# Attention passes of a graph network: batches of 16 steps in place of 32, and what moves with them

**Profile.** One profiled execution on the slowest core, in us unless ns is written; L12 is line 12 of the kernel. 1 busy time (PEld: TensorE's weight loads), 2 busy tenths in 40 slices (PEclk: granted clock), 3 DMA queues, 4 the chain that ended last, 5 costly groups with the idle time before them and its releaser, 6 DMA issues.

```text
span 4355.7 us, 53110 instructions
## 1 busy us (share of the span) xinstructions
PE 2466.4 (57%) x12670; PEld 2033.9 (47%) x12670; DVE 2121.5 (49%) x5069; ACT 2098.1 (48%) x4649; POOL 2743.1 (63%) x2818
## 2 busy tenths in 40 slices
PE   5777784455443444534444755557444437777774
PEld 4666543344432444423333555555333336555553
DVE  5888854456563555640000222221000039999998
ACT  2888853244332334343333544432434417777773
POOL 4777704777717777537777377771777746666661
PEclk9999996555565555555555877778555559999997
DMA  5555503333313333212221233331222123333331
GB/s 180 154 160 160 160 15 72 77 84 85 80 37 82 80 79 81 55 42 53 53 53 52 79 106 105 106 105 29 53 53 53 53 61 100 97 96 97 97 97 34
DMA packets 303591, 360.55 MB, mean 83 GB/s; under 512 B 71579, under 2 KB 244560, under 8 KB 303024
## 3 DMA queue, kind: packets, MB, share of 16 engines
q0 software_dynamic: 102496, 236.78, 21.2%
q1 hardware_dynamic: 198198, 116.08, 10.1%
q10 hardware_dynamic: 2684, 5.18, 0.4%
HBM read 340.45 MB, written 17.32 MB: 82 GB/s over the span
## 4 chain that ended last, share of the span: by engine, by line
POOL 40%; issue 21%; DVE 20%; PE 12%; DVEq 3%; DMA 3%; ACT 1%; ACTq 0%; SPq 0%
POOL big L532 26%; POOL big L545 14%; DVE big L1292 5%; PE ps L664 4%; DVE h_sb L1320 2%; DVE w_run L1595 2%; PE ps L588 2%; PE ps L602 1%; DVE ps L1312 1%; DVE big L1615 1%; DMA big<-table_gat,src_idx 1%; PE ps L775 1%; PE ps L869 1%; DMA big<-table_sage,src_block 1%; PE ps L800 1%
## 5 line engine op out<-in xcount | busy, mean ns | idle before, releaser
L532 POOL DMA_INDIRECT big<-table_sage,src_block x1173 | 1108.5, 945 | 592.9 <-issue 353.4
L545 POOL DMA_INDIRECT big<-table_gat,src_idx x832 | 785.9, 945 | 490.5 <-issue 245.3
L1292 DVE TENSOR_TENSOR big<-big,ps 128x257 f32 (+3 forms) x1664 | 584.9, 352 | 172.9 <-issue 21.5
L518 POOL DMA_INDIRECT rows<-table_pool,src_idx x416 | 477.1, 1147 | 266.2 <-PE ps L801 120.9
L532 POOL DMA_INDIRECT big<-table_mlp,src_block x391 | 370.9, 949 | 171.4 <-issue 117.4
L1060 ACT ACTIVATE rows<-iota,dst_rel 128x128 f32<-128x128 f32 x768 | 243.6, 387 | 264.7 <-PE ps L869 174.5
L869 PE MATMUL ps<-big,rows 128*128 x864 | 196.9, 401 | 261.2 <-DMA big<-table_sage,src_block 259.6
L1292 DVE TENSOR_TENSOR y_sb<-y_sb,ps 128x128 f32 x416 | 119.3, 287 | 418.8 <-PE ps L874 373.9
L869 PEld LDWEIGHTS ps<-big,rows 128*128 128x128 f32 x864 | 170.1, 293 | 287.2 <-issue 287.1
L664 PE MATMUL ps<-w_sb,ea_sb 128*128 128x256 f32 x832 | 208.7, 394 | 127.0 <-DVE h_sb L1320 112.8
L1075 ACT ACTIVATE chain<-chain 4x4 f32<-4x4 f32 (+1 forms) x24 | 7.1, 295 | 532.0 <-DVE y_sb L1506 532.0
(11 more groups left out here) (300 smaller groups left out, 6478.4 us busy)
## 6 DMA issues: line engine op xcount, KB each, us to landing
ea_sb<-in_ea_blocks SPq DMA_DIRECT2D x832, 64.0 KB
ea_sb<-rel_rows SPq DMA_DIRECT2D x208, 128.0 KB
big<-table_sage,src_block POOLq DMA_INDIRECT x1173, 2.5
big<-table_gat,src_idx POOLq DMA_INDIRECT x832
big<-neg_rows SPq DMA_DIRECT2D x104, 128.0 KB
rows<-table_pool,src_idx POOLq DMA_INDIRECT x416
big<-table_mlp,src_block POOLq DMA_INDIRECT x391, 2.8
w_sb<-in_wpack ACTq DMA_DIRECT2D x1, 2374.0 KB, 13.7
```

What stands on the lines that cost most here:

```text
L518: pool.indirect_dma_start(to[g % 2][:, j, 0:ROW[k]], None, table[k], bass.IndirectOffsetOnAxis(src_idx[:, step:step + 1], 0)).then_inc(loa ...
L532: pool.indirect_dma_start(ring[:, (block + RING_FIRST[k]) % (n * G), :], None, table[k], bass.IndirectOffsetOnAxis(src_block[:, block:bloc ...
L545: pool.indirect_dma_start(ring[:, step % GAT_RING, :], None, table[k], bass.IndirectOffsetOnAxis(src_idx[:, step:step + 1], 0))\
L1292: dve.tensor_tensor(to, to, bank_of(j), ALU.add).then_inc(accumulated, 1)
```

**Starting point.**

| | before |
|---|---|
| median of three executions | 4358.38 us (4355.31 to 4358.39) |
| the profiled execution | 4357.57 us, its span 4355.7 us |
| gathers of both attention passes (L545) | 832, busy 945 ns each, first at 699.4 us, last at 1819.1 us |
| VectorE's marking of a group (L1450), first pass | 104, median 343 ns |
| busy over the span: TensorE, VectorE, ScalarE, GpSimd | 57%, 49%, 48%, 63% |
| the chain that ended last, largest shares | GpSimd 40%, issue 21%, VectorE 20%, TensorE 12% |
| granted TensorE clock within the passes | 0.52 to 0.55 of full speed |

**Reference program.**

```python
def _gat_conv(x, src, dst, W, att_src, att_dst, bias, heads, out_c):
    h = (x @ W).reshape(n, heads, out_c)
    a_src = jnp.einsum('nhc,hc->nh', h, att_src)
    a_dst = jnp.einsum('nhc,hc->nh', h, att_dst)
    e = jax.nn.leaky_relu(a_src[src] + a_dst[dst], NEG_SLOPE)
    m = jax.ops.segment_max(e, dst, num_segments=n)
    p = jnp.exp(e - m[dst])
    denom = jax.ops.segment_sum(p, dst, num_segments=n)
    alpha = p / (denom[dst] + 1e-16)
    msg = h[src] * alpha[:, :, None]
    out = jax.ops.segment_sum(msg, dst, num_segments=n)
    return out.reshape(n, heads * out_c) + bias
...
h = jax.nn.elu(_gat_conv(h, src, dst, W1, att_src1, att_dst1, b1, HEADS, out_c))
out = _gat_conv(h, src, dst, W2, att_src2, att_dst2, b2, 1, HID)
```

**Patch.** BATCH goes from 8 groups to 4. A batch has 16 steps, so the turned matrix has 64 rows for four heads instead of 128, and there are 26 batches in a pass in place of 13. The four stages of the chain now fill every slot: each slot holds one stage of one batch. Groups are weighed 8 slots past their own in place of 12 and added 10 past in place of 14. ScalarE marks nodes (MARK) 2 slots past instead of 6. The ring stays 96 steps, now six batches with a semaphore each.

```diff
-BATCH = 8
+BATCH = 4
 NK = NG // BATCH
 STEPS = BATCH * G
-GAT_RING = 3 * STEPS
+GAT_RING = 6 * STEPS
 GAT_RING_AT = NT * (D + 2 * HEADS)
-WEIGH, ADD, MARK = BATCH + 4, BATCH + 6, 6
-assert NG % BATCH == 0 and HEADS * STEPS == P
+WEIGH, ADD, MARK = BATCH + 4, BATCH + 6, BATCH - 2
+assert NG % BATCH == 0 and HEADS * STEPS <= P
...
-        batch_gathered = [sem(f"batch_gathered{q}") for q in range(3)]
+        batch_gathered = [sem(f"batch_gathered{q}") for q in range(GAT_RING // STEPS)]
...
-                            .then_inc(batch_gathered[g // BATCH % 3], 16)
+                            .then_inc(batch_gathered[g // BATCH % (GAT_RING // STEPS)], 16)
...
-            dve.tensor_reduce(step_of_row, ident[:, :].rearrange("p (h s) -> p s h", h=HEADS), AX_X, ALU.add)
-            dve.tensor_reduce(head_of_row, ident[:, :].rearrange("p (h s) -> p h s", h=HEADS), AX_X, ALU.add)
+            dve.tensor_reduce(step_of_row, ident[:, 0:HEADS * STEPS].rearrange("p (h s) -> p s h", h=HEADS), AX_X, ALU.add)
+            dve.tensor_reduce(head_of_row, ident[:, 0:HEADS * STEPS].rearrange("p (h s) -> p h s", h=HEADS), AX_X, ALU.add)
...
-                    loads = sum(1 for p in GAT for y in range(NK) if (GAT[p][0], y) <= (n, x) and y % 3 == x % 3)
-                    dve.wait_ge(batch_gathered[x % 3], 16 * STEPS * loads)
-                    of_src = ring[:, x % 3 * STEPS:(x % 3 + 1) * STEPS, D:D + heads]
+                    place = x % (GAT_RING // STEPS)
+                    loads = sum(1 for p in GAT for y in range(place, NK, GAT_RING // STEPS) if (GAT[p][0], y) <= (n, x))
+                    dve.wait_ge(batch_gathered[place], 16 * STEPS * loads)
+                    of_src = ring[:, place * STEPS:(place + 1) * STEPS, D:D + heads]
```

**After the run.** Slower: a run takes 0.52% more time than it did.

The changed kernel took 4377.65 us (median of 8, 4373.79 to 4385.31), the kernel before 4355.9 us (median of 8, 4353.49 to 4358.39) beside it. The ratio is 1.0052, 95% interval 1.0041 to 1.0063: slower by half a per cent, where 4339 us was forecast.

A forecast was written before the change was run, and what follows sets the result against it. GpSimd's gathers were taken to bound both attention passes still, VectorE needing 19.3 us a batch against 20.0. Two tails shorter by 9.6 us each sum to 19 us less: 4339 us, range 4333 to 4350.

The forecast's parts named there:

- GpSimd's pace bounded the passes before: Both attention passes: GpSimd starts a gather every 1.25 us, 40.0 us for 32 steps; VectorE waits 13.1 us a batch.
- what the tail would give: After each pass's last gather: VectorE's slots fall from 14 to 10, 2 x 9.6 = 19 us less.
- the stall and its size: VectorE waiting for a destination row issued behind SyncE's eight masks: up to 4.9 us a batch.
- the work of the chain's four slots: VectorE's four stage slots, now in every 16-step batch: 25.2 - 10.8 = 14.4 us, against 20.0 us for 16 gathers.
- Its four plain slots: VectorE's plain slots in a batch before the change: 2.36 plus 0.34 us for marking each, 10.8 us for four.
- the rule of the rival: Slower if the first pass's stall exceeds 6.5 us: VectorE's batch takes 21 us, about 4365 us in all; chance 0.05.
- The limit of 20.0 us for a batch: Time of 16 gathers on GpSimd; VectorE's 19.3 us a batch was put just under it, so GpSimd still bounds.

**Why the prediction was wrong.**

**The forecast in short.** GpSimd would go on bounding the attention passes; each tail would lose four plain slots, 9.6 us; VectorE would need at most 19.3 us for a batch of 16 steps (14.4 us of work and 4.9 us of stall) against 20.0 us of gathers. 4339 us, at most 4350.

**Main cause of the outcome.** In the first attention pass VectorE needed 22.2 us for each batch of 16 steps (mean of 20), while GpSimd gathers one in 20.0 us. Of one measured batch of 22.5 us, 17.8 us were work and small waits and 4.7 us a wait for a destination row. SyncE issues that row behind eight mask DMAs, and these had to wait until find_maxima of the batch two back was done: with batches of four slots that is the very slot at whose end the row is needed. With three mask buffers in place of two the row was no longer late, VectorE's batch fell to 17.1 us of work and the kernel to 4344.52 us, 0.46% under the kernel before (ratio 0.9954, 0.9937 to 0.997), where the change as made was 0.52% above the kernel before that ran beside it. The same deeper buffers in the kernel before changed nothing (ratio 1.0, 0.9991 to 1.001).

**Right: GpSimd's pace bounded the passes before.** One gather starts every 1.25 us; VectorE stood waiting for gathered rows in every batch of 32 steps.

**Right: what the tail would give.** From the first logits after the last gather to the end of the pass was 37.4 us and 36.7 us in the two passes before (1220.78 to 1258.14 us and 1822.03 to 1858.72 us). With the stall taken away by the third mask buffer these are 28.5 and 27.9 us (1222.36 to 1250.84 us and 1815.99 to 1843.84 us). That is 17.7 us together, forecast 19. (The 9.6 us for each tail had been added up from 9.45 and 0.3 us, which make 9.75; the difference is small.) The changed kernel has these shorter tails too; in its second pass, where one head needs two masks and the stall was 2.0 us a batch (45.4 us in 23 waits, 1360 to 1818 us), VectorE still waited 1.9 us a batch for gathered rows and the gain came through: this pass was 8.5 us shorter than before.

**Right: the stall and its size.** Forecast up to 4.9 us, measured 4.9 us in the mean of 20 batches. The batch read line by line had 4.7 us: 3.6 us of mask issues, 3.5 us from the row's issue to its use, less 2.4 us of adding and weighing that ran meanwhile. With two mask DMAs in place of eight the stall at the same place was 2.5 us, and the kernel took 4345.29 us, 0.44% under the kernel before beside it.

**Wrong: the work of the chain's four slots, put at 14.4 us.** This term decided the sign. It came from the mean of VectorE's waits over 13 batches: 40.0 us less 13.1 us less 1.7 us, so 25.2 us a batch. Two of these means were taken over the wrong stretch. The wait for gathers held a longest one of 21.7 us near the start of the pass; the other ten between 760 and 1205 us were 12.0 us in the mean. These are the waits of that stretch in the kernel before, and VectorE's timeline over one batch, which waited 11.7 us:

```profile
DVE y_sb L1466 <- DMA big<-table_gat,src_idx: 141.8, 11, 21.7
DVE big L1450 <- DMA ea_sb<-rel_rows: 0.8, 2, 0.7
```

```profile
1060.53 0.38 DVE L1466 TENSOR_TENSOR y_sb<-big,y_sb 128x128 f32<-128x128 f32 x1 [11.72 <-DMA big<-table_gat,src_idx]
...
1076.84 0.34 DVE L1450 TENSOR_SCALAR big<-ea_sb,part 128x512 bf16<-128x512 bf16 x1
...
1087.38 0.35 DVE L1450 TENSOR_SCALAR big<-ea_sb,part 128x512 bf16<-128x512 bf16 x1
...
1087.95 0.56 DVE L1461 TENSOR_REDUCE y_sb<-ps 128x128 f32<-128x384 f32 x1
```

And of the 22.5 us of waits for destination rows all but 0.8 us lay outside 760 to 1205 us, 21.6 us of them before 760 us. A steady batch of the kernel before therefore cost VectorE 1088.5 - 1060.5 = 28.0 us where the forecast had 25.2 us. Its four plain slots took 1087.4 - 1076.8 = 10.5 us (forecast 10.8), and the four slots with a stage 17.5 us. With 17.5 in place of 14.4 the same sum gives 17.5 + 4.9 = 22.4 us against 20.0, so slower; 22.2 us was measured.

**What the rule of the rival was worth.** The forecast named a turn: slower if the stall were above 6.5 us. The stall stayed at 4.9 us and the kernel was slower all the same, so this sign failed: it watched the stall, while of the 5.6 us of room that the forecast left beside 14.4 us of work 3.1 us were already taken by work. The limit of 20.0 us for a batch was in the right place. That it is the sum that counts, and not the kind of it, the run with extra work shows: three mask buffers, no stall, 4.1 us more of scans a batch, so 21.25 us, and 4376.21 us, 0.29% above the kernel before beside it (ratio 1.0029, 1.0019 to 1.004).

**Where the 22 us come from.** These lines are the logits of the last batch of the first pass: in the kernel before, in the changed kernel, and with the third mask buffer.

```profile
1220.78 0.38 DVE L1466 TENSOR_TENSOR y_sb<-big,y_sb 128x128 f32<-128x128 f32 x1 [13.03 <-DMA big<-table_gat,src_idx]
```
```profile
1262.51 0.27 DVE L1467 TENSOR_TENSOR y_sb<-big,y_sb 128x64 f32<-128x64 f32 x1
```
```profile
1222.36 0.27 DVE L1467 TENSOR_TENSOR y_sb<-big,y_sb 128x64 f32<-128x64 f32 x1 [3.41 <-DMA big<-table_gat,src_idx]
```

The changed kernel was 41.7 us behind the kernel before at this point. 20 batches at 22.2 us, 2.2 us over GpSimd's pace, are 44 us of lag; the first gather had started 2.5 us earlier (696.9 against 699.4 us). The shorter tail (28.2 against 37.4 us) takes 9.2 us back, so the first pass ends 32.6 us late. The second pass gives 8.5 us back and the rest of the kernel 2.3 us, and the end is 21.8 us later by the medians of the two kernels (4377.65 against 4355.9), 21.9 us by the spans. The gathers themselves did not slow down: 945 ns each before and after.

The Trainium skill, "DMA: Bandwidth & Descriptors", section "Anatomy of one DMA — SWDGE (gpsimd) path", says that a semaphore wait happens on the issuing sequencer before dispatch, while the DMA engines just consume their queues. The trace agrees: with SyncE held at the masks' wait, the destination row was issued only at 1020.39 us, though its own buffer had been free since the marking at 1010.1 us, and was in use 3.5 us later. The same section of the Trainium skill gives a fixed cost of about 2.0 us for a DMA on GpSimd's path; for these rows of 128 KB on SyncE's queue the trace's median was 3.3 us from issue to landing (18 loads, 1000 to 1100 us), and the measured number is the one to use.

**What to carry to other kernels.**

When a batch is halved, write down each engine's steady cost per batch against the pace of the bounding engine, from one batch in the middle of the pass read line by line, and not from the sum of waits divided by their number: here 14.4 us assumed against 17.5 us measured turned the sign. Look then at every buffer whose depth is counted in batches, since half a batch is half the lead in time; a wait for such a buffer on a shared issuing queue delays the loads behind it as well. When the sum of terms comes within a few per cent of the limit, the chance of the other side is large, even if each term seems safe.

**What the runs showed of the hardware.**

SyncE's issue of a mask took 0.42 us (median of the first pass) whether 32 rows (before) or 16 rows (after) were moved, a new one every 0.46 us; one DMA that filled all 64 rows took 0.51 to 0.57 us. So halving the batch did not halve what its loads cost the issuing engine, and merging four copies into one took most of it away (1.2 us a batch in place of 3.6). The chain's scans did not get shorter with half the rows either: the first scan of find_ends took 0.41 us on 128 rows (before, at 1064.01 us) and 0.40 us on 64 rows (after, at 1006.11 us). The granted TensorE clock inside the first pass was 0.54 of full speed before and 0.50 after (760 to 1205 us, that is near the lower level of 1.2 GHz in both), and 0.50 also with the third mask buffer, which was fast: the clock does not separate the fast kernels from the slow one.
